# Factorised interactions: the first 512 rows in two passes of 256, and all engine orders from one time line

### What does this kernel compute?

```python
e = jnp.stack([tbl_f[ids[:, f]] for f in range(40)], axis=1)      # (2048, 40, 64)
i_idx, j_idx = np.triu_indices(40, k=1)                           # 780 pairs
viW = jnp.einsum('bpd,pde->bpe', e[:, i_idx, :], W)
z = jnp.einsum('bpe,bpe->bp', viW, e[:, j_idx, :])
h = jnp.concatenate([z, dense_ctx], axis=1)
h = jnp.maximum(h @ W_top1 + b_top1, 0.0)                         # 796 -> 512
h = jnp.maximum(h @ W_top2 + b_top2, 0.0)                         # 512 -> 256
y = h @ W_top3                                                    # 256 -> 1
```

### What does the change do?

The first 512 rows are now two passes of 256 rows with the same buffers (`SIZES`, `GROUP_OF`, `COL0`). In these passes one unit holds two a or d items of 256 columns side by side in one PSUM buffer, and VectorE multiplies both in one instruction (two d items share a unit, too). The top layers still run once for 512 rows. The weights are read once for each pass, five times in place of four. The memsets between gathers are gone: gathers of the first two groups follow each other without a spacer, and those of the later ones wait at times for a step of TensorE. A class `Timeline` steps through a model of the four engines when the program is built; at each moment every engine takes the ready step of lowest rank, and the four orders that result are the orders of the program. The three later groups keep their rule for interleaving a and b items; where the reductions, transposes, top layers and sums stand among them is decided by the time line.

```diff
-SIZES = (512, 512, 512, 512)
-GROUPS = len(SIZES)
-GB = max(SIZES)
-FIRST_ROW = [sum(SIZES[:_g]) for _g in range(GROUPS)]
+GB = 512
+GROUPS = B // GB
+
+SIZES = (256, 256, 512, 512, 512)
+GROUP_OF = (0, 0, 1, 2, 3)
+PASSES = len(SIZES)
+FIRST_ROW = [0, *accumulate(SIZES)][:PASSES]
+COL0 = [_r % GB for _r in FIRST_ROW]
 TILES = [_s // P128 for _s in SIZES]
+TILE0 = [_c // P128 for _c in COL0]
+ITEMS = [GB // _s for _s in SIZES]
+OPENING = [GROUP_OF.index(_g) for _g in range(GROUPS)]
+CLOSING = [PASSES - 1 - GROUP_OF[::-1].index(_g) for _g in range(GROUPS)]
 PAIRS = F // 2
 JP = 4
 J0 = PAIRS - JP
...
+def item_order():
+
+
+    out = []
+    for k in reversed(range(PAIRS)):
+        out += [("a", k, jp) for jp in range((J0 if k < B_ROWS else PAIRS) - 1, k, -1)]
+        out += {12: [("d", 16), ("d", 12)], 4: [("d", 8), ("d", 4)], 0: [("d", 0)]}.get(k, [])
     return out
 
...
+def a_units(p):
+
+    step = ITEMS[p]
+    return [("a", tuple(A_ITEMS[i:i + step])) for i in range(0, A_COUNT, step)]
+
+
+def b_units(p):
+    return [("b", k, TILE0[p] + t) for k in reversed(range(B_ROWS)) for t in range(TILES[p])]
...
+def quad_of(p, at):
+
+    return p * QUADS + at * ITEMS[p] // 2
+
+
+QUAD_OF = [quad_of(_p, _a) for _p in range(PASSES) for _a in range(len(A_UNITS[_p]))]
+
+
+def quads_before(a):
+
+    return QUAD_OF[a - P_SLOTS] + 1 if a >= P_SLOTS else 0
+
+
+def quad_units(p, x):
+
+    if ITEMS[p] == 2:
+        return [A0[p] + x]
+    return [A0[p] + a for a in range(2 * x, min(2 * x + 2, A_COUNT))]
+
...
+    def act_load(self, now):
+        waiting = sum(n not in self.mul for n, _ in self.sum_queue)
+        return max(self.free["act"] - now, 0) + 0.24 * (4 * JP * len(self.sum_queue) - self.sum_piece) + waiting
+
+    def dve_load(self, now):
+        return max(self.free["dve"] - now, 0) + 1.13 * (len(self.units) - self.next_mul) + 1.13 * len(self.owed)
+
+    def choices(self):
+
+        n = len(self.units)
+        if n == TOTAL:
+            return []
+        p = sum(n >= u for u in U0[1:])
+        a, b = len(self.a_at) - A0[p], len(self.b_at) - B0[p]
+        more_a, more_b = a < len(A_UNITS[p]), b < len(B_UNITS[p])
+        if ITEMS[p] == 1:
+            if more_b and (a >= B_FIRST + B_APART * b or not more_a):
+                return [(p, B_UNITS[p][b], "pool" if (b + 1) % B_POOL == 0 else "act")]
+            return [(p, A_UNITS[p][a], None)]
+        out = [(p, A_UNITS[p][a], None)] if more_a else []
+        return out + ([(p, B_UNITS[p][b], "b")] if more_b else [])
+
+    def unit_ready(self, p, unit):
+        pair = p * PAIRS + PAIRS - 1 - lowest_pair(unit)
+        return max(self.v.get(pair, NEVER), self.slot_free() + 0.044, self.w_ready(p, unit))
+
+    def next_pe(self):
+        free = self.free["pe"]
+        found = []
+        m = self.next_tr
+        if m < PASSES * PAIRS:
+            found.append((max(self.landed.get(m, NEVER), self.slot_free() + 0.044, self.v_room(m) - 1.3), 0, ("tr", m)))
+        if self.next_red < PASSES * QUADS:
+            p, x = divmod(self.next_red, QUADS)
+            ready = max([self.mul.get(self.a_at[a], NEVER) if a < len(self.a_at) else NEVER for a in quad_units(p, x)])
+            part, at = z_part(x)
+            if at == 0 and part == 1:
+                ready = max(ready, self.z0d.get(p, NEVER))
+            elif at == 0 and (p or part):
+                ready = max(ready, self.z.get((p, part - 1) if part else (p - 1, len(PART_ENDS) - 1), NEVER))
+            found.append((ready, 3, ("red", p, x)))
+        g = self.next_ztr
...
+            if now >= NEVER:
+                continue
+            order = 2 if self.dve_load(now) < 1.3 else 4
+            if unit[0] == "b" and ITEMS[p] == 2:
+                by = "act" if self.act_load(now) < 4.5 else "dve"
+                a, b = len(self.a_at) - A0[p], len(self.b_at) - B0[p]
+                ahead = b / len(B_UNITS[p]) > a / len(A_UNITS[p])
+                order += 0.5 if ahead else -0.5
+                order += 0.8 if by == "dve" else 0
+            found.append((self.unit_ready(p, unit), order, ("main", p, unit, by)))
+        found = [f for f in found if f[0] < NEVER]
+        if not found:
+            return NEVER, None
+        now = max(free, min(f[0] for f in found))
+        order, ready, step = min(((f[1], f[0], f[2]) for f in found if f[0] <= now), key=lambda x: x[:2])
+        return now, step
+
...
+    def next_dve(self):
+        found = []
+        if self.next_z0 < PASSES and self.next_z0 in self.z0c:
+            found.append((self.z0c[self.next_z0], 0, ("z0", self.next_z0)))
+        n = self.next_mul
+        if n < len(self.units):
+            p, unit = self.units[n]
+            ready = self.main[n]
+            if unit[0] == "b":
+                i = self.b_at.index(n) if n not in self.b_of else self.b_of[n]
+                ready = max(ready, self.sums.get(i - PB_SLOTS, NEVER) if i >= PB_SLOTS else 0.0)
+            else:
+                a = self.a_of[n]
+                q = quads_before(a)
+                ready = max(ready, 0.0 if not q else self.red[q - 1] if q <= len(self.red) else NEVER)
+                if is_d(unit):
+                    ready = max(ready, self.mixed.get(a, NEVER))
+            found.append((ready, 1, ("mul", n)))
+        if self.owed:
+            found.append((self.mul[self.owed[0][0]] + 0.02, 2, ("sum", *self.owed[0])))
+        found = [f for f in found if f[0] < NEVER]
...
+    def do_pool(self, now, step):
+        if step[0] == "sum":
+            self.sums[step[2]] = now + POOL_SUM_US
+            self.pool_owed.pop(0)
+            self.pool.append(("sum", step[2], None))
+            self.free["pool"] = now + POOL_SUM_US
+            return
+        m = step[1]
+        mark = None
+        if GROUP_OF[m // PAIRS] > 1:
+            done = [e for e in self.ends if e[0] <= now]
+            if done and done[-1][1:] != self.mark:
+                mark = self.mark = done[-1][1:]
+            self.due = max(self.due, now - 2 * GATHER_US) + GATHER_US
+        self.pool.append(("gather", m, mark))
+        self.pair_left -= 1
+        if self.pair_left == 0:
+            self.landed[m] = now + 2.8
+            self.pair_at += 1
+            if self.pair_at < PASSES * PAIRS:
+                self.pair_left = GATHERS[self.pair_at // PAIRS]
+        self.free["pool"] = now + GATHER_RUN_US
+
...
+            for i in range(len(self.b_of), len(self.b_at)):
+                self.b_of[self.b_at[i]] = i
+            turns = [(*self.next_pe(), self.do_pe), (*self.next_dve(), self.do_dve), (*self.next_act(), self.do_act),
+                     (*self.next_pool(), self.do_pool)]
+            now, step, do = min(turns, key=lambda x: x[0])
+            if now >= NEVER:
                 break
-            marks.append(None if extra else (step[0], count[step[0]]))
...
+PLAN = Timeline().run()
+PE_STEPS, ACT_STEPS, DVE_STEPS, POOL_STEPS = PLAN.pe, PLAN.act, PLAN.dve, PLAN.pool
+UNITS, A_AT, B_AT, B_BY = PLAN.units, PLAN.a_at, PLAN.b_at, PLAN.b_by
+A_INDEX = {_n: _a for _a, _n in enumerate(A_AT)}
...
+def columns(p, unit):
+
+    g = GROUP_OF[p]
+    items = sorted(unit[1], key=lambda item: v_slot(g, item[-1]))
+    return [(item, SIZES[p] * n) for n, item in enumerate(items)]
...
+            tile, summed = [0] * (PASSES * PAIRS), 0
+            for kind, x, mark in POOL_STEPS:
...
-                        mark = next(marks) if m >= RUN_PAIRS else None
-                        if mark:
-                            kind, count = mark
-                            pool.wait_ge({"main": main_done, "red": red_done, "mlp": mlp_done}[kind], count)
-                        elif (m, t, f) > (0, 0, 0):
-                            rests += 1
-                            pool.memset(rest[:, :] if m >= PAIRS else rest[:, :P128], 0.0).then_inc(rested, 1)
-                            pool.wait_ge(rested, rests)
...
+                q, r = divmod(x, PAIRS)
+                g = GROUP_OF[q]
+                t, f = divmod(tile[x], 2)
+                if tile[x] == 0:
+                    if r == 0 and g > 1:
+                        pool.wait_ge(mul_done, U0[OPENING[g - 1]])
+                    wait(pool, tr_done, tr_before(x))
+                tile[x] += 1
+                if mark:
+                    engine, count = mark
+                    pool.wait_ge({"main": main_done, "red": red_done, "mlp": mlp_done}[engine], count)
+                field = 2 * (PAIRS - 1 - r) + f
+                pool.indirect_dma_start(
+                    out=natural_rows(x, t)[:, D * f:D * f + D], out_offset=None, in_=tables[field][:, :],
+                    in_offset=bass.IndirectOffsetOnAxis(
+                        ap=idx[:, FIRST_ROW[q] // P128 + t, field:field + 1], axis=0),
+                ).then_inc(landed(x), 16)
...
+                        if at[0] == at[1]:
+                            v = V[:, at[0]:at[0] + 1, cols].unsqueeze(1).to_broadcast([P128, 2, 2, rows])
+                        else:
```

(203 more changed lines are left out.)

611 lines of the change are left out of this document (359 added, 252 removed).

### Where does the old version spend its time?

The page is one execution under the profiler, slowest core; times in us unless marked ns, Lnnn a source line. Parts: engine busy times, 40 slices in busy tenths (PEclk is TensorE's granted clock), DMA queues, the critical chain, the costliest instruction groups (busy, mean ns, idle before and its releaser), DMA issues.

```text
span 1351.7 us, 45492 instructions
## 1 busy us (share of the span) xinstructions
PE 1244.2 (92%) x17376; PEld 487.5 (36%) x17376; DVE 930.9 (69%) x801; ACT 934.3 (69%) x6893; POOL 738.1 (55%) x934
## 2 busy tenths in 40 slices
PE   1568889999999999999999999998999999999999
PEld 0112233344344433344333434333333433333333
DVE  0246577889884657788886566787886646889990
ACT  0146566686766667798776667798885758879981
POOL 7866545555556655655656655565565665551100
PEclk9879999999999999999999999998999999999999
DMA  4121212222221212222222221221322212221200
GB/s 158 25 58 39 60 38 78 68 53 77 79 60 38 79 37 57 78 58 78 57 78 58 58 58 44 70 70 43 83 72 58 79 37 57 77 55 45 81 22 1
DMA packets 34200, 81.81 MB, mean 61 GB/s; under 512 B 12144, under 2 KB 12672, under 8 KB 33856
## 3 DMA queue, kind: packets, MB, share of 16 engines
q1 hardware_dynamic: 13472, 57.88, 14.0%
q0 software_dynamic: 20480, 21.01, 7.8%
q10 hardware_dynamic: 32, 0.01, 0.0%
HBM read 78.84 MB, written 0.01 MB: 58 GB/s over the span
## 4 chain that ended last, share of the span: by engine, by line
PE 74%; DVE 8%; issue 7%; ACT 6%; POOL 3%; another core or an unknown queue 1%; DMA 0%; DVEq 0%; ACTq 0%
PE Ups L762 31%; PE Ups L755 16%; PE Zps L782 15%; PE Ups L804 7%; DVE P L698 5%; ACT PB L599 5%; DVE PB L687 2%; PE Ups L741 2%; POOL VN L579 2%; PE Ups L811 2%; ACT V L611 1%; ACT P L618 1%; POOL rest L576 1%; DVE zB L669 0%
## 5 line engine op out<-in xcount | busy, mean ns | idle before, releaser
L599 ACT ACTIVATE PB<-PB 128x64 f32<-128x64 f32 x3344 | 801.6, 243 | 186.5 <-DVE PB L687 163.8
L698 DVE TENSOR_TENSOR P<-Ups,V 128x1024 f32<-128x1024 f32 x504 | 602.7, 1219 | 268.3 <-PE Ups L762 195.1
L579 POOL DMA_INDIRECT stage<-tbl,idx x512 | 483.4, 944 | 392.7 <-PE Ups L762 165.3
L762 PE MATMUL Ups<-V,wf 64*32 64x512 f32 x8384 | 642.0, 603 | 32.1 <-DVE P L698 10.5
L599 ACT ACTIVATION_READ_ACCUMULATOR PB<-PB 128x1 f32 x3344 | 630.1, 188 | 0.0
L687 DVE TENSOR_TENSOR PB<-Ups,VN 128x1024 f32<-128x1024 f32 x256 | 312.1, 1220 | 111.8 <-PE Ups L755 51.7
L755 PE MATMUL Ups<-wf,V 64*32 64x512 f32 x4096 | 352.3, 600 | 25.2 <-issue 11.1
L782 PE MATMUL Zps<-P,sel 64*32 64x512 f32 x4192 | 341.5, 597 | 1.5 <-issue 0.7
L762 PEld LDWEIGHTS Ups<-V,wf 64*32 64x32 f32 x8384 | 192.1, 107 | 341.1 <-issue 174.3
L579 POOL DMA_INDIRECT VN<-tbl,idx x128 | 121.0, 945 | 89.1 <-PE Ups L762 39.9
L755 PEld LDWEIGHTS Ups<-wf,V 64*32 64x32 f32 x4096 | 102.3, 107 | 186.7 <-issue 118.3
(11 more groups left out here) (25 smaller groups left out, 135.7 us busy)
## 6 DMA issues: line engine op xcount, KB each, us to landing
wf<-w_units SPq DMA_DIRECT2D x84, 640.0 KB
stage<-tbl,idx POOLq DMA_INDIRECT x512
VN<-tbl,idx POOLq DMA_INDIRECT x128
w1s<-w SPq DMA_DIRECT2D x1, 1792.0 KB
w2s<-w SPq DMA_DIRECT2D x1, 512.0 KB
idx<-ids SPq DMA_DIRECT2D x1, 320.0 KB, 2.9
z<-dense_t SPq DMA_DIRECT2D x4, 32.0 KB
y<-z ACTq DMA_DIRECT2D x4, 2.0 KB
```

What stands on the lines that cost most here:

```text
L579: pool.indirect_dma_start(out=natural_rows(m, t)[:, D * f:D * f + D], out_offset=None, in_=tables[field][:, :], in_offset=bass.IndirectOff ...
L599: last = act.activation(p, p, ACT.Copy, accum_out=zB[:, t, at:at + 1])
L698: dve.tensor_tensor(p, Ups[:, slot, :, :rows], v, ALU.mult).then_inc(mul_done, 1)
L762: last = pe.matmul(Ups[out, slot, bank, :size], wf[rows, c % W_SLOTS, at + 32 * strip:at + 32 * strip + 32], V[rows, v_slot(g, pair), :siz ...
```

### How long did it take before?

| | us |
|---|---|
| time, median of 3 (lowest to highest) | 1349.09 (1348.62 to 1353.38) |
| the profiled execution, its time | 1353.48 |
| its span in the profile | 1351.7 |
| TensorE matmul busy | 1244.2 (92%) |
| VectorE busy | 930.9 (69%) |
| ScalarE busy | 934.3 (69%) |
| GpSimd busy | 738.1 (55%) |
| matmuls recorded (items and reductions: L762, L755, L782) | count 8384, 4096, 4192 |

### Did it help?

The edit cost 21.4% of the run time.

The changed kernel took 1639.36 us (median of 9; 1632.76 to 1645.62) against 1350.09 us for the kernel before, a ratio of 1.214 (95% interval 1.212 to 1.217): 289 us slower. The profiled execution spans 1642.9 us, and its mean granted clock is 0.913 where the kernel before had 0.985.

A forecast was written before the change was run, and what follows sets the result against it. The prediction took TensorE to be bound by field arrival in the first 200 us and held back by hidden waits from 400 to 1250 us. Sum: 1349 - 45 - 35 + 6 = 1275 us, 8 times in 10 between 1228 and 1330.

The forecast's parts named there:

- Gathers without memsets, about 1.3 us each, bring all fields of the first pass near 115 us: First 200 us: four gathers per pair and no memsets give the first pass its fields near 115 us instead of about 220.
- The ramp: First 200 us, where TensorE waits for fields: earlier fields cut forced idle by roughly 50 us, counted at -45 us.
- 256-column matmuls: Item and reduction work of the first 512 rows: doubled matmul and weight-load instructions for a quarter of the work, +6 us.
- A greedy order that wins part of 120 us: From 400 to 1250 us: reductions placed where VectorE is behind win part of some 120 us of hidden waits, -35 us, uncertain.
- the 850 us stretch: From 400 to 1250 us: 11658 matmuls were counted as about 730 us of work, leaving some 120 us of waits.
- The strongest way to the other side: Whole kernel: mistimed fixed orders, and 256-column streams costing +75 us in the first group, give about 1375 us; slower had 0.12.

### Why was the prediction wrong?

The forecast was 1275 us (1228 to 1330), faster; the kernel took 1639 us against 1350. The main cause is that the change let GpSimd's gathers follow each other without a gap, 1.25 us apart, and such gathers hold up TensorE's dispatch. With nothing changed but memsets between the gathers, the time fell from 1639 to 1482 us (short memsets of 0.22 us, gathers 1.44 us apart in the first group) and to 1405 us (long ones of 0.54 us, 1.77 us apart): 235 of the 289 us. The kernel before lost far less by the same step: without its 96 memsets it took 1359 us, 9 us more, since most of its gathers wait for steps of TensorE and stay spaced.

**Gathers without memsets, about 1.3 us each, bring all fields of the first pass near 115 us.** This is the step that failed: the forecast counted the missing memsets as time won and put what closely spaced gathers do to TensorE at nothing. A gather did take 1.25 us from start to start, and its 0.94 us did not change. But the 80 gathers of the first pass were all started only at 168 us, and the 160 of both passes at 383 us (274 us in the kernel before, where the forecast had about 220). GpSimd fills a ring of four staging buffers, which TensorE's transposes free, and TensorE was being held up by the gathers themselves: from 400 to 424 us it ran 12 matmuls, and from 414 on its instructions started 1.40 us apart. GpSimd waited 311 us for transposes. The prediction took the memsets for a plain pause of GpSimd and priced them at their own length; they were spacing.

**The granted clock was lower, too.** In the 24 us with 12 matmuls it was 0.50, 1.2 GHz, and over the run 0.913 against 0.985; with the long memsets it was 0.988. It came back with the spacing alone, and what it cost by itself no run shows. The Trainium skill, in "TensorE: Matmul & The Clock Gate", section "HAM oscillation — how this bites in real kernels", describes an engine that waits between bursts and starts each burst at the low clock. The rows agree: at 0.50 the engine had been nearly idle, and in a stretch of 60 us with 1607 matmuls it was granted 0.96.

**The ramp, counted at -45 us, and 256-column matmuls, counted at +6 us.** Two passes were worth something once the gathers were spaced: with long memsets the same kernel took 1405 us in two passes and 1439 us in one, 35 us less where the two terms together gave 39. That the two numbers lie so close is in part luck. Group 0, where both terms belong, took 14 us less (419 against 433); another 14 us came in group 1 (338 against 352), for which the forecast had no term. With unspaced gathers, two passes and one took the same (1639 and 1642 us), so the halved columns were not the trouble. What they cost was not measured alone. In a stretch of the changed kernel without gathers (500 to 553.5 us) 1352 matmuls of 256 columns and 192 of 512 ran; with sixteen of the latter in 0.86 us that leaves at most 32 ns for one of 256 columns, against 27 for half of a 512-column one. Over all 6288 of them that is an estimate of at most some 30 us, so +6 us may have been too low.

**A greedy order that wins part of 120 us, counted at -35 us.** No run shows a gain. The last two groups, where both kernels let gathers wait for steps of TensorE, took 604.1 us before, 605.5 us after and 609.1 us with long memsets. The forecast's count of matmuls for the 850 us stretch was off as well: 11658 matmuls, 168 of them at 0.43 us and the rest at sixteen in 0.86 us, are 690 us and not 730, so it had left 160 us and not 120 for waits. Either way such a gap is not yet a gain: nothing in the rows showed that another order would close it.

**The strongest way to the other side: orders that are off and 256-column streams that cost a third more, 1375 us.** The side came out, by a cause that was not on the list. The trace of the kernel before had a hint of it: 29 steps of 0.7 us between the starts of TensorE's instructions, 24 of them while two gathers 1.25 us apart were being issued or within 1.3 us after, though such moments make up only 210 of its 1352 us.

**What stays open.** With long memsets the changed kernel is still 4.0% above the kernel before: groups 0, 1 and 2 take 30, 17 and 11 us more, group 3 takes 6 us less. Gathers 1.77 us apart bring the first fields later than the 1.4 us of the kernel before, the orders differ, and half of the columns may cost more than half of the time; no run parts these. Gathers even 1.77 us apart may be part of it: from 100 to 400 us no wait of TensorE for a transfer shows, and it ran 20 matmuls per us, where the stretch of the changed kernel without any gather had 29 per us, with the same share of 256-column ones (87 and 86%):

```profile
500.00:553.50 53.50, 52.76 (x1564) 36.71 (x1556) 47.12 (x41) 46.47 (x350) 0.00 (x0) 0.97 0.33 103
```

With the gathers paced by waits for TensorE in all groups the first group was 9.4 us faster than before, but the gathers then arrived late for the second (+66 us). Nor do the runs show what in the chip the gathers and TensorE's dispatch share. Blocks of instructions being loaded are not it in the slow stretch, where the queue that carries them moved nothing between 390 and 436 us:

```profile
## 3 DMA queue, kind: packets, MB, share of 16 engines
q0 software_dynamic: 928, 0.95, 10.8%
q1 hardware_dynamic: 41, 0.21, 1.9%
```

Those are the queues of the changed kernel that moved packets there: the gathers and the weights, and no instruction queue.

### What carries over to other kernels?

A pause that a tuned kernel keeps on an engine with idle time may be spacing that protects another engine; before it is priced at its own length, look in the trace at what the other engines do beside it, above all at idle time put down to "issue". A static schedule built from a model is only as good as the interactions that the model has: this one gave every engine its own durations, and had none in which a gather slows TensorE. Undoing one small part of a large change on the chip (here a memset and a wait ahead of some gathers) found the main cause, where reading the whole change had not.

### What did the runs show of the hardware?

TensorE's dispatch depends on how closely GpSimd's gathers follow each other. Where five or more gathers in a row kept their spacing to within 0.02 us (after the first 60 us), TensorE started 6.8 instructions (matmuls and weight loads) per us at 1.25 us in the changed kernel (226 us in all), 9.0 at 1.44 us with the memsets put back (one run of gathers, 27 us), and 35.3 at 1.77 us with long memsets (486 us); counted in the traces, stretches that also lacked fields included, so the spacing is not all of the difference. Even at 1.77 us each gather left a mark: with long memsets, from 100 to 400 us, TensorE started 51 to 69 instructions per us in the first 0.2 us after a gather began, 7 to 20 between 0.7 and 1.2 us after, and 81 to 108 between 1.4 and 1.6 us.

The Trainium skill, "SBUF — State Buffer", section "Who interferes with whom", says that PE and ACT never wait on anyone. That is a statement on the ports of the memory, and these runs don't show a port; but as a rule for TensorE's pace beside gathers it doesn't hold here, as 12 matmuls in 24 us beside 20 gathers show, and the measurement decides.
